# Attention kernel on eight cores: DMA issue order, a six-deep values ring, and other PSUM banks for two products

### What is the reference?

```python
unary = inputs @ unary_w.T + unary_b
unary_weight = softmax(unary, axis=1).reshape(bs * n_head, -1, 1)
query = (inputs @ wq_w.T + wq_b).reshape(bs * n_head, -1, dph)
key   = (inputs @ wk_w.T + wk_b).reshape(bs * n_head, -1, dph)
value = (inputs @ wv_w.T + wv_b).reshape(bs * n_head, -1, dph)
mu_query = query - query.mean(axis=1, keepdims=True)
mu_key   = key - key.mean(axis=1, keepdims=True)
pair_weight = softmax(einsum('bnd,bmd->bnm', mu_query, mu_key) / sqrt(dph), axis=2)
attn = unary_weight + pair_weight
output = (attn @ value).reshape(bs, -1, attn_dim)
output = output + inputs @ res_w.T + res_b
```

### What was edited?

SyncE issues the crossings of a double slot ahead of its input loads, and crosses the values of groups s-3 and s-2 in place of s-5 and s-4, into a ring of six buffers in place of four. The output product of odd groups goes into the first values' bank, no longer into the bank of queries and keys; the first values of odd groups go into `s_banks`. TensorE does the first projection of a double slot ahead of the first values, and VectorE copies it ahead of a small reciprocal. Two tiles of constants now lie in the output buffers.

```diff
--- before.py
+++ after.py
@@ -63,21 +63,19 @@
         def sem(name):
             return ctx.enter_context(nc.semaphore(name))
 
-        X_RING, SPLIT_RING, VR_RING, QK_RING, V_RING, ATTN_RING, ROW_RING, OUT_RING = 6, SPAN + 3, SPAN + 10, 4, 4, 4, 4, 3
+        X_RING, SPLIT_RING, VR_RING, QK_RING, V_RING, ATTN_RING, ROW_RING, OUT_RING = 6, SPAN + 3, SPAN + 10, 4, 6, 4, 4, 3
 
 
         ident = sb("ident", [128, 128])
         wqk = sb("wqk", [E, 2, A])
         wqk_hi = sb("wqk_hi", [E, 2, A], F32R)
         wqk_lo = sb("wqk_lo", [E, 2, A], F32R)
-        wvru = sb("wvru", [E, VRU])
         wvru_hi = sb("wvru_hi", [E, VRU], F32R)
         wvru_lo = sb("wvru_lo", [E, VRU], F32R)
         w_mean = sb("w_mean", [E, 2, NH, DPH])
         bqk = sb("bqk", [A, NH, 2])
         b_centred = sb("b_centred", [A, 2])
         ones = sb("ones", [1, F])
-        b_row = sb("b_row", [1, VRU])
         bvru = sb("bvru", [F, VRU])
 
 
@@ -96,6 +94,8 @@
         attn = sb("attn", [N, ATTN_RING, NH, GROUP, N])
         attn_t = sb("attn_t", [N, 2, GROUP, NH, N])
         o_sb = sb("o_sb", [F, OUT_RING, GROUP, A])
+        b_row = o_sb[0:1, 0, :, :].rearrange("p b a -> p (b a)")[:, 0:VRU]
+        wvru = o_sb[:, 1, :, :].rearrange("p b a -> p (b a)")[:, 0:VRU]
         u_logit = sb("u_logit", [F, 2, SPAN_BS, NH])
         u_neg_max = sb("u_neg_max", [SPAN_BS, NH])
         u_exp = sb("u_exp", [SPAN_BS, NH, F])
@@ -140,6 +140,8 @@
         u_inv_ready, u_soft_ready = sem("u_inv_ready"), sem("u_soft_ready")
         unary_turned, unary_copied = sem("unary_turned"), sem("unary_copied")
 
+        first_value_bank = vru_banks[:, 0:BANK]
+
         def span_bank(s):
 
             return o_bank if 0 <= s < SINGLE else t_banks[:, 0:BANK]
@@ -176,7 +178,9 @@
 
         def value_banks(u, pair):
 
-            return s_banks if u < SPAN and pair == 1 else vru_banks
+            if u < SPAN:
+                return s_banks if pair == 1 else vru_banks
+            return s_banks if u % 2 == 1 and pair == 0 else vru_banks
 
         def score_banks(c):
 
@@ -194,7 +198,7 @@
 
             if d >= GROUPS - 6:
                 return o_bank if d % 2 == 1 else qk_bank
-            return qk_bank if d % 2 == 1 and d < SINGLE - 7 else o_bank
+            return first_value_bank if d % 2 == 1 and d < SINGLE - 7 else o_bank
 
         def shared(c):
 
@@ -242,7 +246,7 @@
                 for g in range(NH):
                     for h in range(NH):
                         sp.dma_start(v[half(h), to:to + n, g, :, :],
-                                     vr[half(g), of:of + n, h, :, :]).then_inc(v_crossed[(t + 1) // 2 % 2], DMA)
+                                     vr[half(g), of:of + n, h, :, :]).then_inc(v_crossed[(t + 1) // 2 % (V_RING // 2)], DMA)
 
             def store(e):
                 sp.wait_ge(o_copied, e + 1)
@@ -276,21 +280,21 @@
                 load_on(s + SPAN + X_RING)
 
             for s in range(0, SINGLE, 2):
-                if s >= 4:
-                    token_values(s - 5)
-                for t in (s + SPAN + X_RING, s + SPAN + X_RING + 1):
-                    if exists(t):
-                        load_on(t)
+                if s >= 2:
+                    token_values(s - 3)
                 if exists(s - 7):
                     store(s - 7)
                 if exists(s - 6):
                     store(s - 6)
                 cross(s)
                 cross(s + 1)
+                for t in (s + SPAN + X_RING, s + SPAN + X_RING + 1):
+                    if exists(t):
+                        load_on(t)
 
             for s in range(SINGLE, GROUPS + 7):
-                if s % 2 == 0 and exists(s - 5):
-                    token_values(s - 5)
+                if s % 2 == 0 and exists(s - 3):
+                    token_values(s - 3)
                 if s < GROUPS - 2:
                     store(s - 7)
                 if exists(s):
@@ -573,10 +577,10 @@
                     output(da)
                 if exists(db):
                     output(db)
+                wait(dve, offset_ready, span(s))
+                centre(s, QUERY)
                 if exists(ca):
                     inverse(ca, 1)
-                wait(dve, offset_ready, span(s))
-                centre(s, QUERY)
                 values(ua, 0)
                 if exists(cb):
                     inverse(cb, 0)
@@ -668,7 +672,13 @@
             def values(u, pair):
                 wait(pe, lo_ready, u + 1)
 
-                wait(pe, vru_copied, 2 * u + pair - (u < SPAN))
+                if u < SPAN:
+                    wait(pe, vru_copied, 2 * u + pair - 1)
+                elif value_banks(u, pair) is vru_banks:
+                    pe.wait_ge(vru_copied, 2 * u + (pair if u % 2 == 0 else 0))
+                else:
+                    wait(pe, exp_done, 2 * (u - SPAN - 3))
+                    wait_copied(pe, u - SPAN - 6, 1)
                 for k in range(2):
                     to = value_banks(u, pair)[:, k * BANK:k * BANK + VRU]
                     hi, lo = (part[:, u % SPLIT_RING, 2 * pair + k, :] for part in (x_hi, x_lo))
@@ -683,10 +693,10 @@
                 wait(pe, exp_done, 2 * (c - 1))
                 if c % 2 == 0 and late(c):
                     pe.wait_ge(vru_copied, 2 * GROUPS)
+                elif c % 2 == 1:
+                    pe.wait_ge(vru_copied, min(2 * (c + 2 + SPAN) + 1, 2 * GROUPS))
                 elif c >= 4:
-                    wait_copied(pe, min(c - 4, SINGLE - 7), 1)
-                elif c % 2 == 1:
-                    pe.wait_ge(vru_copied, 2 * SPAN)
+                    wait_copied(pe, c - 4, 1)
                 else:
                     pe.wait_ge(offset_ready, 1)
                 for b in range(GROUP):
@@ -725,11 +735,13 @@
                     pe.wait_ge(unary_copied, span(s))
 
             def weighted(d):
-                pe.wait_ge(v_crossed[(d + 1) // 2 % 2], NH * NH * DMA * ((d + 1) // V_RING + 1))
+                pe.wait_ge(v_crossed[(d + 1) // 2 % (V_RING // 2)], NH * NH * DMA * ((d + 1) // V_RING + 1))
 
                 wait(pe, o_copied, d if SINGLE - 7 <= d < GROUPS - 6 else d - 1)
+                if output_bank(d) is first_value_bank:
+                    pe.wait_ge(vru_copied, 2 * (d + 7 + SPAN))
                 if output_bank(d) is qk_bank:
-                    pe.wait_ge(qk_copied, min(2 * (d + 7), 2 * GROUPS))
+                    pe.wait_ge(qk_copied, 2 * GROUPS)
                 for b in range(GROUP):
                     if b % 2 == 0:
                         wait_copied(pe, d, b // 2)
@@ -792,9 +804,9 @@
                     if j == 4:
                         pe.wait_ge(unary_copied, span(s))
                     weighted(s - 6)
+                project(s, QUERY)
+                wait(pe, o_copied, s - 6)
                 values(ua, 0)
-                wait(pe, o_copied, s - 6)
-                project(s, QUERY)
                 if exists(s - 5):
                     turn_attn(s - 5, 0)
                     turn_attn(s - 5, 1)
```

### What does the profiler show before the change?

The page is one execution under the profiler, slowest core; times in us unless marked ns, Lnnn a source line. Parts: engine busy times, 40 slices in busy tenths (PEclk is TensorE's granted clock), DMA queues, the critical chain, the costliest instruction groups (busy, mean ns, idle before and its releaser), DMA issues.

```text
span 440.6 us, 13541 instructions; the slowest of 8 cores (436.6 to 440.6 us)
## 1 busy us (share of the span) xinstructions
PE 417.2 (95%) x4828; PEld 358.8 (81%) x4828; DVE 359.3 (82%) x818; ACT 298.2 (68%) x1342; POOL 300.4 (68%) x581
## 2 busy tenths in 40 slices
PE   8876899999999999999999999999999999999994
PEld 7754688888888888888988888888888888777874
DVE  4872788888889988888889888998898888776793
ACT  4953356877766667877666677776666776678781
POOL 4920668867776788767776887767778877367760
PEclk9996889999999999999999999999999999999997
DMA  7415356677756776776666578766665455555574
GB/s 190 130 47 136 77 110 148 173 192 170 162 133 171 170 171 180 190 183 135 148 187 170 165 173 193 189 158 138 177 173 155 120 144 132 134 145 148 143 197 140
DMA packets 105012, 68.26 MB, mean 155 GB/s; under 512 B 71921, under 2 KB 88562, under 8 KB 104946
## 3 DMA queue, kind: packets, MB, share of 16 engines
q1 hardware_dynamic: 104946, 67.40, 60.8%
HBM read 17.04 MB, written 16.78 MB: 77 GB/s over the span
## 4 chain that ended last, share of the span: by engine, by line
PE 77%; DVE 13%; ACT 3%; DMA 3%; SPq 2%; issue 1%; POOL 0%; DVEq 0%; POOLq 0%
PE qk_bank L664 9%; PE vru_banks L675 7%; PE o_bank L738 6%; PE t_banks L716 6%; PE qk_bank L666 6%; PE qk_bank L665 6%; PE s_banks L695 5%; PE qk_bank L738 5%; PE vru_banks L676 5%; PE vru_banks L677 5%; PE s_banks L716 5%; PE t_banks L695 5%; DVE qk L463 4%; ACT attn L390 3%; DVE vr L479 3%; DVE neg_max L492 3%
## 5 line engine op out<-in xcount | busy, mean ns | idle before, releaser
L324 POOL TENSOR_SCALAR attn<-attn,row_inv,unary 128x128 f32<-128x128 f32 x504 | 217.8, 449 | 113.8 <-DVE row_inv L498 102.3
L390 ACT ACTIVATE attn<-s_banks,neg_max 128x128 f32<-128x128 f32 x256 | 90.4, 381 | 85.0 <-DVE neg_max L492 84.9
L463 DVE TENSOR_TENSOR qk<-qk_bank,offset 128x512 f32<-128x512 f32 x128 | 88.2, 689 | 36.4 <-PE qk_bank L666 35.1
L479 DVE TENSOR_TENSOR vr<-vru_banks,bvru 128x512 f32<-128x512 f32 x120 | 82.7, 689 | 10.7 <-PE vru_banks L677 8.9
L313 POOL TENSOR_TENSOR x_lo<-x_in,x_hi 128x512 fp32r<-128x512 f32 x64 | 80.7, 1283 | 13.5 <-ACT x_hi L366 13.5
L390 ACT ACTIVATE attn<-t_banks,neg_max 128x128 f32<-128x128 f32 x216 | 77.4, 434 | 6.5 <-DVE neg_max L492 6.5
L675 PE MATMUL vru_banks<-wvru_hi,x_lo 128*128 128x258 f32 x240 | 74.6, 311 | 3.1 <-DVE u_logit L485 2.4
L676 PE MATMUL vru_banks<-wvru_lo,x_hi 128*128 128x258 f32 x240 | 68.7, 286 | 0.0
L677 PE MATMUL vru_banks<-wvru_hi,x_hi 128*128 128x258 f32 x240 | 68.6, 286 | 0.0
L664 PE MATMUL qk_bank<-x_hi,wqk_lo 128*128 128x512 f32 x128 | 61.7, 482 | 5.0 <-DVE qk L463 3.3
L675 PEld LDWEIGHTS vru_banks<-wvru_hi,x_lo 128*128 128x128 f32 x240 | 46.0, 192 | 21.1 <-issue 15.1
(11 more groups left out here) (91 smaller groups left out, 722.7 us busy)
## 6 DMA issues: line engine op xcount, KB each, us to landing
x_in<-x SPq DMA_DIRECT2D x64, 256.0 KB, 4.0
qk<-qk SPq DMA_DIRECT2D x128, 128.0 KB, 3.0
out<-o_sb SPq DMA_DIRECT2D x64, 256.0 KB, 3.9
v<-vr SPq DMA_DIRECT2D x124, 128.0 KB, 2.7
v<-vr SPq DMA_DIRECT2D x8, 64.0 KB, 2.1
wvru<-w_vru SPq DMA_DIRECT2D x1, 129.0 KB, 2.1
wqk<-w_qk SPq DMA_DIRECT2D x1, 128.0 KB, 5.5
b_row<-b_vru SPq DMA_DIRECT2D x1, 1.0 KB
```

Source lines behind the costliest of these rows:

```text
L324: last = nc.gpsimd.tensor_scalar(attn[:, c % ATTN_RING, g, b, :], attn[:, c % ATTN_RING, g, b, :], row_inv[:, c % ROW_RING, g, b:b + 1], u ...
L390: last = nc.scalar.activation(attn[:, c % ATTN_RING, g, b, :], score_banks(c)[:, g * BANK + b * N:g * BANK + (b + 1) * N], ACT.Exp, bias=n ...
L463: nc.vector.tensor_tensor(qk[:, s % QK_RING, which, :, 0:NH + 1:2, :].rearrange("p b g f -> p g b f"), qk_bank[:, :].rearrange("p (b g f) ...
L479: nc.vector.tensor_tensor(vr[:, (u + 1) % VR_RING, :, batches, :].rearrange("p c b d -> p b c d"), by_bank[:, :, 0:VR].rearrange("p k (c d ...
```

### What were the times without the change?

| | before |
|---|---|
| time, median of 3 runs | 441.9 us (441.06 to 466.97) |
| the profiled execution's own time | 442.37 us |
| its span on the slowest core | 440.6 us |
| TensorE matmul busy | 417.2 us (95%) |
| VectorE busy | 359.3 us (82%) |
| ScalarE busy | 298.2 us (68%) |
| GpSimd busy | 300.4 us (68%) |
| chain that ended last | TensorE 77%, VectorE 13%, ScalarE 3%, DMA 3% |
| TensorE's granted clock from 100 to 400 us | 1.00 |

### What was predicted before the run?

The prediction took TensorE as the loop's limit, with brief stops where a bank alternates with VectorE. It summed 441.9 - 8 (loop) - 4 (waits outside the loop) = 430 us, range 421 to 442 us.

### What happened to the run time?

Faster: a run takes 4.6% less time than it did.

| | before | after |
|---|---|---|
| time, median | 441.91 us (441.06 to 466.97) | 421.73 us (420.93 to 451.14) |
| ratio after to before | | 0.9543, 95% interval 0.9519 to 0.9567 |
| span of the profiled execution | 440.6 us | 419.8 us |
| TensorE matmul busy | 417.2 us | 407.4 us |
| VectorE busy | 359.3 us | 359.1 us |

The change makes the kernel 20.2 us faster (4.6%). The ratio leaves out the runs at 451.14 and 466.97 us, in which one die had a lower clock.

A forecast was written before the change was run, and what follows sets the result against it.

The forecast's parts named there:

- The wait at the start and the end: Outside the steady loop: TensorE's waits of 4.8 us for a crossing and 2.6 us for values lose about 4 us.
- The rest turning into other waits: Outside the steady loop: of 7.4 us of TensorE waits, what remains beyond about 4 us removed becomes other waits.
- The loop: Steady double slots: the key projection no longer waits for the query copy; 28 at 0.3 us make 8 us.
- the forecast's two terms: Per steady double slot: odd output leaving the query-key bank saves 0.2 to 0.3 us, values alternating banks perhaps 0.1 us.
- The way to the other side: Steady loop: values wait 0.4 us a slot for ScalarE's copies, kernel takes 453 us; chance 0.06 for slower by over 2%.

### Why was the prediction right in its direction and too small?

The forecast was 430 us, 12 us less than before: 8 us from the steady loop, by a PSUM bank that no longer goes back and forth between TensorE and VectorE, and 4 us from TensorE's two long waits for DMA at the start and the end. Measured: 421.73 us, 20.2 us less, only just inside the range of 421 to 442 us. Two causes of like size make the outcome. One is the order in SyncE's queue, where input loads stood ahead of the first crossing of queries and keys: with only these loads moved behind the crossings, the kernel took 433.12 us against 440.96 us, 7.8 us less. The other is the new banks and the new order on TensorE and VectorE: with these alone it took 432.79 us against 440.96 us, 8.2 us less. The earlier crossing of the values, alone, gave 2.4 us by the ratio. That the second cause gave as many us as were forecast for the loop is luck: only 4.6 of its 8.2 us lie in the loop (medians over the cores), the others at the start, where nothing was forecast for it.

**The wait at the start and the end: forecast 4 of 7.4 us; measured 13.5 us in the stages around them** (9.1 and 4.4 us on the slowest cores; 8.3 us of the 9.1 with only the loads moved). This term is the one that failed, and it failed on three counts.

- "The rest turning into other waits" didn't happen at the start. With only the loads moved, the distance from the first projection to the first scores fell from 12.04 to 7.17 us, the whole wait of 4.8 us.
- The wait was not the whole price. Behind its 4.8 us of idling the granted clock stood at 0.50, the lower of the two levels (1.2 in place of 2.4 GHz), until about 46 us. With the same wait filled by matmuls that do nothing useful, the clock stayed at 1.00 and the stage behind it, from the first scores to the first scores of an odd group, fell from 12.48 to 9.07 us: 3.4 us on the slowest core, seven tenths of the wait on top of it, and 1.9 to 3.5 us over the eight cores. The Trainium skill ("TensorE: Matmul & The Clock Gate", Part 1) says that "the default state is throttled, and activity releases the throttle"; the filled wait agrees with it, at 1.00 where the idle wait left 0.50. A second, shorter fall of the clock came behind a wait of 2.2 us for VectorE in the third double slot, on seven of the eight cores before: this double slot takes 12.7 to 13.0 us on them and 11.7 us on the eighth. VectorE's copy ahead of the reciprocal shortens that wait; with this copy alone the slot takes 11.2 to 11.3 us on all cores. In the changed kernel the clock fell ahead of the steady loop on one core alone, not the slowest, behind a wait of 2.1 us for a crossing.
- At the end, the wait of 2.6 us that the forecast counted stood with two smaller ones (0.4 and 0.7 us) and a last product at the lower clock (1.89 us for 1.10). With the values' crossing moved alone, the last stage, from the last scores of an odd group to the end, fell from 18.03 to 13.70 us on the slowest cores, and from 16.9 to 13.8 us by the medians over the cores. The reason is again order in the queue: before, the last values' crossing stood behind two output stores that wait for VectorE.

The forecast had no term for the first projection itself, which starts 1.9 us sooner by the medians over the cores (24.8 to 22.9 us), because TensorE does it ahead of the first values. With the old order and the odd output's old bank put back into the changed kernel it starts at 24.7 us again.

**The loop: forecast 8 us; measured 5.3 us over 24 double slots** (5.0 by the medians over the cores). The mechanism is there, but in fewer slots than thought. The forecast read a stop ahead of the key projection in one slot and took it that others would stop longer. In that slot there was no stop to gain: the key projection starts right behind the small transposes, and from the transposes of the attention (the turning) to it there are 1.01 us before and, with the copy done much earlier, 1.01 us after. Three of four double slots have such a small product there, and only the fourth stopped. TensorE's timeline of such a fourth slot before:

```profile
256.17 1.03 PE L716 MATMUL s_banks<-ident,attn 128*128 128x128 f32 x8
257.19 0.50 PE L664 MATMUL qk_bank<-x_hi,wqk_lo 128*128 128x512 f32 x1
...
259.50 0.39 PE L666 MATMUL qk_bank<-x_hi,wqk_hi 128*128 128x512 f32 x1
259.86 0.36 PE L675 MATMUL vru_banks<-wvru_hi,x_lo 128*128 128x258 f32 x1
```

and after:

```profile
242.85 1.04 PE L726 MATMUL s_banks<-ident,attn 128*128 128x128 f32 x8
243.65 0.48 PE L668 MATMUL qk_bank<-x_hi,wqk_lo 128*128 128x512 f32 x1
...
245.95 0.39 PE L670 MATMUL qk_bank<-x_hi,wqk_hi 128*128 128x512 f32 x1
246.23 0.36 PE L685 MATMUL s_banks<-wvru_hi,x_lo 128*128 128x258 f32 x1
```

From the turning to the key projection it is 1.02 us before and 0.80 us after: 0.22 us, as forecast, but in one slot of four, so 1.3 us over six such slots. With the odd output's old bank and the old order put back it is 1.01 us again, so this gain is theirs.

From the last query matmul to the odd values (the first values of an odd group) it is 0.36 and 0.28 us; with the odd values in other banks these no longer wait for VectorE. In the three other kinds of slot this second gain is larger. One of them before, from the last query matmul over the odd values to the next turning:

```profile
234.24 0.39 PE L666 MATMUL qk_bank<-x_hi,wqk_hi 128*128 128x512 f32 x1
234.58 0.36 PE L675 MATMUL vru_banks<-wvru_hi,x_lo 128*128 128x258 f32 x1
...
235.38 1.03 PE L716 MATMUL t_banks<-ident,attn 128*128 128x128 f32 x8
```

and after:

```profile
221.21 0.39 PE L670 MATMUL qk_bank<-x_hi,wqk_hi 128*128 128x512 f32 x1
221.44 0.29 PE L685 MATMUL s_banks<-wvru_hi,x_lo 128*128 128x258 f32 x1
...
222.17 1.04 PE L726 MATMUL t_banks<-ident,attn 128*128 128x128 f32 x8
```

By the medians over all cores and spans the first distance is 0.08 to 0.11 us shorter and the second 0.07 to 0.08 us, which makes some 3.3 us over the 24 double slots, the fourth kind included. With the odd output's old bank and the old order put back, but the values still alternating, both gains stay; with the crossings moved alone, the values crossed sooner alone, or VectorE's copy alone, neither is there. So they belong to the alternating values, and the forecast's two terms changed places: 0.2 to 0.3 us per double slot was forecast for the freed bank, where it gave 0.22 us in one slot of four, and perhaps 0.1 us for the values, which gave 0.14 us on average.

The freed bank does one thing more, which is no gain over the kernel before. VectorE's copy ahead of the reciprocal, alone, made the loop longer (302.8 us for 301.7), through six waits of 0.3 us for the copy of the odd output, one in each span. With the odd output back in the bank of queries and keys in the changed kernel there are six of 0.5 us, and the loop is 2.9 us longer. With the bank freed there are none.

**The way to the other side** was that the odd values, now in the scores' banks, would wait for ScalarE's copies. In one double slot after, ScalarE's copies start at 219.97 us, take 1.16 us and end at 221.13, 0.3 us ahead of the values at 221.44; no wait of values for ScalarE is among TensorE's waits. ScalarE got earlier with TensorE: these copies start 2.09 us behind the start of TensorE's turning before (233.00 and 230.91 us), and 2.07 us after (219.97 and 217.90 us).

Open is what makes the clock rise again sooner on some cores than on others: in the kernel before it was low for 7 us on three cores and for 10 or 14 us on five, with the banks and order alone for 7 us on all eight. Open is also why the parts together gave some 2 us more than the product of the parts alone.

### What carries over to other kernels?

In a queue that issues in order, ask of each transfer what its wait makes those behind it wait for: a load that is needed only some slots later should not stand ahead of a crossing that the next slot needs, nor a store ahead of the last input of the drain. Price an idle stretch of TensorE by the granted clock behind it as well, not by its length alone; filling it with matmuls that do nothing useful separates the two prices in one run. And before a stop in one iteration is multiplied by the iterations, look at each kind of iteration: here a small product filled the stop in three of four. Where the time is that of the slowest of several cores, look at the others too before a stage of one core is taken for the gain: here one stage of the slowest core lost 4.3 us, the median core's 3.1 us.

### What did the runs show of the hardware?

A wait of 4.8 us on TensorE cost a further 3.4 us on the slowest core, and 1.9 to 3.5 us over the eight cores, through the granted clock, which stood at 0.50 until about 46 us on the slowest core. Shorter waits can be enough: with the crossings moved alone, the clock fell to 0.50 behind a wait of 2.2 us on four of the eight cores (0.58 over 48 to 52 us on the slowest), and on two others it stayed at 1.00 behind a wait of the same length in the same double slot. So the same wait takes the clock down on some cores of one execution and not on others.
